# The y transfers of the experts on two queues, and expert weights four experts at a time

**Trace summary.** The page is one execution under the profiler, slowest core; times in us unless marked ns, Lnnn a source line. Parts: engine busy times, 40 slices in busy tenths (PEclk is TensorE's granted clock), DMA queues, the critical chain, the costliest instruction groups (busy, mean ns, idle before and its releaser), DMA issues. The chain is left out here.

```text
span 3697.2 us, 62542 instructions
## 1 busy us (share of the span) xinstructions
PE 3556.2 (96%) x15356; PEld 2087.2 (56%) x15356; DVE 3104.5 (84%) x5906; ACT 3138.3 (85%) x11858; POOL 2712.7 (73%) x2685
## 2 busy tenths in 40 slices
PE   7999999999999999999999999999887999999986
PEld 4555555555555555555555555554445777777655
DVE  5999999999999999999999999997456777777441
ACT  6999999999999999999999999997665777777650
POOL 4787878878787887878878787886563888888820
PEclk8999999999999999999999999999997999999989
DMA  1000000000000000000001000000001111211146
GB/s 47 1 1 1 12 1 1 12 1 1 1 12 1 1 13 1 1 1 13 1 1 30 1 1 1 1 1 1 1 1 39 57 57 55 60 55 58 54 165 239
DMA packets 73641, 92.67 MB, mean 25 GB/s; under 512 B 9852, under 2 KB 37507, under 8 KB 73283
## 3 DMA queue, kind: packets, MB, share of 16 engines
q1 hardware_dynamic: 67746, 85.27, 7.7%
q10 hardware_dynamic: 5536, 3.41, 0.3%
HBM read 79.75 MB, written 4.46 MB: 23 GB/s over the span
## 5 line engine op out<-in xcount | busy, mean ns | idle before, releaser
L479 POOL TENSOR_TENSOR a_s<-a_s,a_row_inv 128x1024 f32<-128x1024 f32 x512 | 973.7, 1902 | 475.0 <-DVE a_row_inv L564 475.0
L424 ACT ACTIVATE a_s<-a_ps_s,a_minus_top 128x64 f32<-128x64 f32 x4096 | 1186.7, 325 | 13.6 <-DVE a_minus_top L518 5.1
L305 PE MATMUL a_ps_s<-a_x_k,a_q_t 128*128 128x512 f32 x2048 | 969.3, 596 | 13.2 <-ACT a_s L424 11.7
L316 PE MATMUL a_ps_u<-a_a_t,x_tok 128*128 128x512 f32 x2048 | 963.7, 593 | 0.8 <-ACT a_u_t L401 0.8
L424 ACT ACTIVATION_READ_ACCUMULATOR a_s<-a_ps_s,a_minus_top 128x1 f32 x3584 | 782.9, 218 | 0.0
L551 DVE TENSOR_TENSOR a_a_t<-a_ps_t,a_c_t 128x512 f32<-128x512 f32 x1024 | 653.6, 680 | 60.9 <-PE a_ps_t L36 59.0
L485 POOL TENSOR_TENSOR a_half_sum<-a_s 128x512 f32<-128x512 f32 x512 | 653.7, 1277 | 0.4 <-POOL a_part_sum L489 0.4
L36 PEld LDWEIGHTS a_ps_t<-ident,a_s 128*128 128x128 f32 x4096 | 479.5, 141 | 273.3 <-issue 269.2
L518 DVE TENSOR_REDUCE a_minus_top<-a_ps_s 128x16 f32<-128x1024 f32 x512 | 594.4, 1161 | 11.9 <-PE a_ps_s L305 11.9
L316 PEld LDWEIGHTS a_ps_u<-a_a_t,x_tok 128*128 128x128 f32 x2048 | 359.2, 190 | 410.5 <-issue 405.4
L437 ACT ACTIVATE a_s<-a_s 128x1024 f32<-128x1024 f32 x512 | 546.9, 1068 | 2.8 <-POOL a_s L479 2.8
(11 more groups left out here) (251 smaller groups left out, 5103.0 us busy)
## 6 DMA issues: line engine op xcount, KB each, us to landing
m_reach<-sums SPq DMA_DIRECT2D x128, 256.0 KB, 3.1
r_ring_w<-in_L_ffn_weight SPq DMA_DIRECT2D x128, 256.0 KB, 6.4
x_in<-in_x SPq DMA_DIRECT2D x8, 512.0 KB, 4.6
x_tok<-in_x SPq DMA_DIRECT2D x16, 256.0 KB, 6.0
m_c_t<-m_bc_t SPq DMA_DIRECT2D x32, 128.0 KB, 2.3
r_y<-r_y_quad ACTq DMA_DIRECT2D x128, 2.0 KB
out<-r_u SPq DMA_DIRECT2D x8, 256.0 KB, 3.1
out<-r_u ACTq DMA_DIRECT2D x8, 256.0 KB, 3.7
```

Source lines behind the costliest of these rows:

```text
L305: last = nc.tensor.matmul(ps_s[:, t % 2, half * 512:half * 512 + 512], q_t[:, u % 2, j * P:(j + 1) * P], x_k[:, b % 2, half * 512:half * 5 ...
L316: last = nc.tensor.matmul(ps_u[:], x_tok[:, b % 2, i, :], a_t[:, u % 2, i, :], start=(i == 0), stop=(i == TILES - 1))
L424: last = nc.scalar.activation(s[:, t % RING, g * L:(g + 1) * L], ps_s[:, t % 2, g * L:(g + 1) * L], ACT.Exp, bias=minus_top[:, t % 2, g:g ...
L479: pool.tensor_tensor(view, view, row_inv[:, t % 2, :, None].to_broadcast([P, F, L]), ALU.mult).then_inc(scaled1, 1)
```

**Starting point.**

| what | us |
|---|---|
| time, median of 3 runs | 3701.16 |
| lowest and highest | 3696.4, 3707.77 |
| the profiled execution's own time | 3698.91 |
| its span | 3697.2 |
| PE busy in the span | 3556.2 (96%) |
| first matmul of an expert (L1515) starts at | 3583.9 |
| last transfer of y issued at | 3672.8 |
| share of the chain that ended last put down to L1630, the issues of y | 2% |

**Task.**

```
def _L1_ffn_ref(x, gate_w, gate_b, weight1, weight2):
    B, S, D, E, H, O, K = (512, 2048, 128, 64, 512, 128, 8)
    logits = jnp.einsum('bsd,ed->bse', x, gate_w) + gate_b
    probs = jax.nn.softmax(logits, axis=1)
    vals, idx = jax.lax.top_k(probs.transpose(0, 2, 1), K)
    ...
    pooled = jnp.einsum('bked,bke->bed', gathered, topv)
    h = jnp.concatenate([pooled.transpose(1, 0, 2), ones], axis=-1)
    h = jax.nn.gelu(jnp.einsum('ebd,edh->ebh', h, weight1), approximate=False)
    h = jnp.concatenate([h, ones], axis=-1)
    out = jnp.einsum('ebh,eho->ebo', h, weight2)
    ...
    outputs = outputs.at[jnp.arange(Bn)[:, None], flat_idx].add(weighted)
```

**Change tried.** ScalarE issues four of a step's eight transfers of y (the even rows b) and SyncE the other four (the odd rows). SyncE's loop is written by steps: weights 1 of step n+5, weights 2 of step n+3, then the odd half of y of step n-2. The weights of four experts come in one transfer of 1 MB instead of four of 256 KB, with one semaphore for each step's place in the ring, and TensorE waits once for all four experts.

```diff
--- before.py
+++ after.py
@@ -1354,14 +1354,15 @@
 PAD = P // QUAD
 
 
-def load_w1(sp, d, ring, e, r):
-
-    sp.dma_start(ring["w1"][:, r], d["L1_ffn_weight1"][e, 0:C, :]).then_inc(ring["w1_loaded"][r], 16)
-
-
-def load_w2(sp, d, ring, e, r):
-
-    sp.dma_start(ring["w2"][:, r], d["L1_ffn_weight2"][e, 0:4 * P, :].rearrange("(p j) c -> p j c", p=P)).then_inc(ring["w2_loaded"][r], 16)
+def load_w1(sp, d, ring, q, p):
+
+    sp.dma_start(ring["w1"][:, QUAD * p:QUAD * p + QUAD], d["L1_ffn_weight1"][QUAD * q:QUAD * q + QUAD, 0:C, :].rearrange("e c f -> c e f")).then_inc(ring["w1_loaded"][p], 16)
+
+
+def load_w2(sp, d, ring, q, p):
+
+    sp.dma_start(ring["w2"][:, QUAD * p:QUAD * p + QUAD],
+                 d["L1_ffn_weight2"][QUAD * q:QUAD * q + QUAD, 0:4 * P, :].rearrange("e (p j) c -> p e j c", p=P)).then_inc(ring["w2_loaded"][p], 16)
 
 
 def mixture(nc, d, k):
@@ -1378,7 +1379,7 @@
         ps = lambda name, shape: ctx.enter_context(nc.psum_tensor("r_" + name, shape, F32))
         ring = {"w1": sb("ring_w1", [P, RING, HID]), "w2": sb("ring_w2", [P, RING, H1, C])}
         for w in ("w1", "w2"):
-            ring[w + "_loaded"] = [sem(f"{w}_loaded{r}") for r in range(RING)]
+            ring[w + "_loaded"] = [sem(f"{w}_loaded{p}") for p in range(TURN)]
         w1, w2 = ring["w1"], ring["w2"]
         u, u_t = sb("u", [P, ALL, C]), sb("u_t", [P, 2, GROUP * P])
         stats, mean_var = sb("stats", [P, 2, GROUP, 6]), sb("mean_var", [P, 2, GROUP, 2])
@@ -1409,6 +1410,11 @@
         out_tiles = d["out"].rearrange("b l f c -> (b l f) c").rearrange("(g i p) c -> g p i c", i=GROUP, p=P)
         w1_d, w2_d = d["L1_ffn_weight1"], d["L1_ffn_weight2"]
 
+        def move(queue, q, par):
+
+            for r in range(QUAD):
+                e = QUAD * q + r
+                queue.dma_start(y[E * par + e:E * par + e + 1, :, C * par:C * par + C], y_quad[PAD * r + par:PAD * r + B:2, q % 2, :]).then_inc(y_moved[q % 2], 16)
 
         def rows_of(g):
             return slice(E * (g // 2 % 2), E * (g // 2 % 2) + E)
@@ -1424,19 +1430,22 @@
                 sp.dma_start(gate_w[E * i:E * i + E], d["L1_ffn_gate_w"]).then_inc(gate_loaded, 16)
                 sp.dma_start(gate_row[:, E * i:E * i + E], d["L1_ffn_gate_b"].rearrange("(a e) -> a e", a=1)).then_inc(gate_loaded, 16)
             sp.dma_start(b1_rows[:].rearrange("e p j -> e (p j)"), w1_d[:, C, :]).then_inc(b_loaded, 16)
-            for e in range(RING):
-                load_w1(sp, d, ring, e, e)
-                load_w2(sp, d, ring, e, e)
+            for q in range(TURN):
+                load_w1(sp, d, ring, q, q)
+                load_w2(sp, d, ring, q, q)
             sp.wait_ge(blank, 1)
             for r in range(QUAD):
                 sp.dma_start(b2[PAD * r:PAD * r + B], w2_d[r::QUAD, HID, :].rearrange("(a q) c -> a q c", a=1).to_broadcast([B, QUADS, C])).then_inc(b2_loaded, 16)
-            for q in range(TURN, QUADS):
-                sp.wait_ge(h_made, q - TURN + 1)
-                for r in range(QUAD):
-                    load_w1(sp, d, ring, QUAD * q + r, QUAD * (q % TURN) + r)
-                sp.wait_ge(y_made, q - TURN + 1)
-                for r in range(QUAD):
-                    load_w2(sp, d, ring, QUAD * q + r, QUAD * (q % TURN) + r)
+            for n in range(QUADS + 2):
+                if n + TURN < QUADS:
+                    sp.wait_ge(h_made, n + 1)
+                    load_w1(sp, d, ring, n + TURN, n % TURN)
+                if 0 <= n - 2 < QUADS - TURN:
+                    sp.wait_ge(y_made, n - 1)
+                    load_w2(sp, d, ring, n - 2 + TURN, (n - 2) % TURN)
+                if n >= 2:
+                    sp.wait_ge(y_biased, n - 1)
+                    move(sp, n - 2, 1)
             for s in range(SETS):
                 for half in range(2):
                     sp.wait_ge(summed, 4 * s + 2 * half + 2)
@@ -1510,8 +1519,8 @@
                     pe.wait_ge(pool_copied, SETS)
                 if q >= 2:
                     pe.wait_ge(h_copied, q - 1)
+                pe.wait_ge(ring["w1_loaded"][q % TURN], 16 * (q // TURN) + 16)
                 for r in range(QUAD):
-                    pe.wait_ge(ring["w1_loaded"][p + r], 16 * (q // TURN) + 16)
                     last = nc.tensor.matmul(ps_a[PAD * r:PAD * r + PAD, place, :], pooled[:, QUAD * q + r, :], w1[:, p + r, :], start=True, stop=True)
                 last.then_inc(h_made, 1)
 
@@ -1520,8 +1529,8 @@
                 pe.wait_ge(h_done, q + 1)
                 if q >= 2:
                     pe.wait_ge(y_biased, q - 1)
+                pe.wait_ge(ring["w2_loaded"][q % TURN], 16 * (q // TURN) + 16)
                 for r in range(QUAD):
-                    pe.wait_ge(ring["w2_loaded"][p + r], 16 * (q // TURN) + 16)
                     for j in range(H1):
                         last = nc.tensor.matmul(ps_c[PAD * r:PAD * r + PAD, place, 0:C], h[:, place, j, r, :], w2[:, p + r, j, :], start=(j == 0), stop=(j == H1 - 1))
                 last.then_inc(y_made, 1)
@@ -1622,13 +1631,6 @@
                     act.wait_ge(h_turned, q - 1)
                 nc.scalar.activation(h_raw[:, q % 2], ps_a[:, q % 2, :], ACT.Copy).then_inc(h_copied, 1)
 
-            def move(q):
-                act.wait_ge(y_biased, q + 1)
-                for r in range(QUAD):
-                    e = QUAD * q + r
-                    for par in range(2):
-                        act.dma_start(y[E * par + e:E * par + e + 1, :, C * par:C * par + C], y_quad[PAD * r + par:PAD * r + B:2, q % 2, :]).then_inc(y_moved[q % 2], 16)
-
             def gelu(q):
                 act.wait_ge(h_biased, q + 1)
                 act.wait_ge(blank, 4)
@@ -1641,7 +1643,8 @@
                 if 1 <= n <= QUADS:
                     gelu(n - 1)
                 if n >= 2:
-                    move(n - 2)
+                    act.wait_ge(y_biased, n - 1)
+                    move(act, n - 2, 0)
             for s in range(SETS):
                 for half in range(2):
                     act.wait_ge(summed, 4 * s + 2 * half + 2)
```

**Forecast.** ScalarE's issues of y bound the steps before, the weight stream after; y complete near 3661 us against 3674.6 saves about 13 us, less about 1 for latencies, giving 3689 us, between 3677 and 3700.

**Outcome.** The kernel needs nearly the same time, 0.23% less.

The changed kernel takes 3694.74 us (median of 20 runs, 3689.61 to 3699.1) against 3704.36 us before (20 runs, 3696.12 to 3708.63). The ratio of the times is 0.9977, 95% interval 0.9970 to 0.9984, so about 8.5 us are saved (9.6 us between the two medians).

What follows compares the result with a forecast made beforehand.

Steps and rivals of the forecast that it cites:

- ScalarE's queue as the pacer before: Experts' steps: ScalarE issues eight y transfers at 0.61 us each, 0.61 + 4.24 us, making a step of 5.08 us.
- The weights cap the gain: Experts outside the ring: 23.1 MB of weights at 384 GB/s take 60 us, 5.5 us a step, so not all gain arrives.
- whatever the queues do: Weight stream's end: the 23.1 MB, from about 3587 us, end near 3647 us independently of the queues.
- all of 20 us: Unthrottled saving: 16 steps x 1.0 = 16 us, 20 with the end.
- The end: After the last steps: ScalarE's run of sixteen transfers, 9.73 us, halves and gives back about 4 us.
- The steps: Experts' steps: ScalarE keeps four issues, 2.4 us, so unthrottled steps fall from 5.08 towards TensorE's 4.1 us.
- the likeliest case: Whole kernel: faster by over 0.3%, chance 0.58; within 0.3% 0.36, slower 0.06.
- the bias of step 10: Odd half of y behind weights on the sync queue: this bias waits until some 21 MB landed, near 3642 us.
- the bias of step 12: Odd half of y behind weights on the sync queue: this bias waits until 3647 us.
- Larger weight transfers as a small matter: SyncE's weight issues: fewer, larger ones cost little; a 512 KB issue took 373 ns, a 256 KB one 557.
- The way to slower: Odd transfers wait behind up to two steps' weights: steps about 5.6 us, 16 x 0.5 us lost, about 3706 us.

**Why the forecast held in kind and missed in part.**

**The main cause of the size of the gain.** The change takes the pace away from ScalarE's queue and hands half of y to a queue that is full of weights. This odd half stands behind up to two steps' weights: its last 2 KB transfer lands 8.4 us after its issue, and the bias two steps on waits for it (47.2 us in ten waits). So the steady steps take 5.6 us, close to the 5.5 us that a step's 2.1 MB of weights need at 382 to 384 GB/s, instead of TensorE's 3.9. With the odd half issued by GpSimd, the stretch from the first expert matmul to the spreading of y took 73.1 us, against 83.1 us with it on SyncE's queue and 90.7 us before, and the bias waited for y 7.0 us instead of 47.2, at the same load of the DMA engines. The Trainium skill, DMA: Bandwidth & Descriptors, section "Queues, rings and completion order", has SyncE and ScalarE own one ring each on the same DMA engines, the descriptors of a ring taken in its order on each engine, and each engine taking turns between the rings that have work. The 8.4 us behind the weights and the 7.0 us of waits on another queue agree with that.

**ScalarE's queue as the pacer before: right.** Eight issues took 4.85 us of each step of 5.08 us. (The forecast called the step their sum; the other 0.23 us lie between the issues.) With the larger weight transfers alone, all of y still on ScalarE, the stretch stayed at 90.9 us; with half of the issues on GpSimd the steps took 3.9 us on average up to step 9, until the weights held TensorE back.

**The weights cap the gain: right in kind, but not "whatever the queues do".** The forecast named the stream of 23.1 MB and the odd half's place behind it as the reason why not all of 20 us arrives. With the weight transfers of steps 5 to 15 left out, the stretch was 69.0 us, 21.7 us under that of before, so that was about the unthrottled gain, and 14.1 us of it are lost to the weights. Of these, 10.0 came back when only the odd half was put on another queue, GpSimd's; the weights' own share is the other 4.1. The end of the stream did move with the queues: the last weights landed 69.3 us after the first expert matmul before and 66.2 us after it in the changed kernel, where the forecast had 63 for both.

**The end: right.** The last run of issues was to halve and save about 4 us. From the last bias to the spreading it is 4.6 us instead of 8.1, so 3.5 us.

**The steps: mis-sized, and that is the miss.** The forecast was 3689 us, 12 less than before, and the changed kernel took 3694.74, 9.6 less by the medians and 8.5 by the ratio. The forecast had y complete near 3661 us against 3674.6, 13 us less, and took off 1 us for latencies; the stretch became 7.6 us shorter. A gain above 0.3% was called the likeliest case, and the measured one is 0.23%. The stated range, 3677 to 3700 us, reached from twice the forecast gain to almost none, so that the time fell inside it says little.

The error sits in two terms. First, the bias of step 10 was to come when 21 MB of weights had moved, at 3642 us, 58 us after the first expert matmul; it came 61.2 us after it. The bytes were on time: from 3590 to 3648.5 us, 57.8 us after that matmul, the DMA engines moved 58.5 us x 360 GB/s = 21.1 MB. But the last of the twenty transfers of 1 MB that make up the 21 MB, issued at 3639.25, landed only 11.8 us later, at 3651.05, while bytes of the next were moving already, and y behind it later still; the bias followed at 3651.90. Second, the bias of step 12 was put at the moment when all weights have landed, 3647 us, 63 us after the first matmul and 5 us after that of step 10. It came 68.3 us after it, 7.2 us after that of step 10. Weights were not what it waited for: the bias of step 11 waited for y once more (2.8 us), and for step 12 ScalarE first issued four transfers of y, 2.9 us, before it made the copy that TensorE turns and multiplies. Together that is the 5 us. From there to the spreading the forecast had 14 us and it took 14.8 (three more steps 10.1, the landing 4.6).

**Larger weight transfers as a small matter: too little said.** The forecast spoke only of their being cheap for SyncE. They are what makes the split pay: with y split but each expert's weights in a transfer of its own, SyncE had twelve issues a step, its steps took 7.0 us, the stretch 94.8 us, and the kernel was no faster than before (ratio 1.0007, 0.9998 to 1.0016).

**The way to slower: the mechanism was there, the size not.** Steps of 5.6 us did come, from the odd half behind the weights, and they did lose time: from the bias of step 3 to that of step 10 the changed kernel took 39.3 us, against 36.2 before. They made no loss in all because they end there. From step 10 to step 15 it took 17.3 us against 24.3, at 3.0 to 3.9 us a step, where ScalarE's queue held about 5 before. The forecast's way to slower had them in all 16 steps.

**What to carry to other kernels.**

Before a small, awaited transfer is moved to another queue to save issue time, look at what that queue carries: here it landed after the large transfers issued ahead of it, 8.4 us after its issue, and a ring of two places turned that delay into the pace. Put it on a queue without bulk traffic (10.0 us here), or give its source more places (6.9 us here). And count the issues per step of every queue, not only of the one that is relieved: splitting y and joining the weights gave nothing one by one and 0.23% together.

**What the runs showed of the hardware.**

An issue on ScalarE's queue can get slower when SyncE issues small transfers at the same moment. The 2 KB transfers of y take 580 ns at the median on ScalarE's queue when ScalarE issues them all, beside SyncE's issues of weights, or shares them with GpSimd. They take 717 ns in the changed kernel, where SyncE issues the other half beside them, and 730 ns with SyncE's weight transfers left out. So there it goes with SyncE's issues of y and not with the load of weights; four issues take 2.8 to 2.9 us and not 2.4. But with y split and each expert's weights apart, and with four places for y_quad, the median stayed at 581 ns, so what decides is open. The Trainium skill, Perfetto Trace Analysis, section "DMA Instruction — HWDGE (DVE, Sync)", says that the block which makes the descriptors is shared and locked for one user at a time, and that the wait for the lock is part of the reported duration. The 717 and 730 ns fit that, the 580 and 581 ns don't speak for it, and no run here shows the lock itself.

GpSimd, idle in this stretch, issued the same transfers in 521 ns each at the median. A size of 1 MB in one issue cost SyncE 652 and 620 ns at the median (16 issues each of first and second weights), against 557 ns for 256 KB of first weights in the kernel before, so four times the size cost 63 to 95 ns more. Once y was off SyncE's queue its weight issues took 2.2 and 2.7 us at the median, with 14.7 us to landing. That is near the 2.7 us that 1 MB takes at 382 GB/s (an estimate), as if each issue waited for room behind the earlier ones; no run here shows that directly.
